# A gated delta-rule layer in 32 rounds: gating ahead of U, half an output quarter ahead of the first products, one batch's queries scaled before the last norm

### Which function is being tuned?

```python
q, k, v, z, b, a = projections of xn by W_qkvz, W_ba    # 16 q/k heads, 32 v heads of 128
q, k, v = silu(causal conv of 4 taps over each)
beta = sigmoid(b);  g = -exp(A_log) * softplus(a + dt_bias)
q = q / rms(q) / 128;  k = k / rms(k) / sqrt(128)
# chunks of C = 64 steps; g is cumulated inside a chunk
decay = tril(exp(g_i - g_j))
T = inverse(I + stril((k * beta) k^T * decay))
v_c = T (v * beta);  kcd = T (k * beta * exp(g))
for each chunk:
    attn = (q k^T) * decay
    v_new = v_c - kcd @ state
    out = (q * exp(g)) @ state + attn @ v_new
    state = state * exp(g_last) + (k * exp(g_last - g))^T @ v_new
h = norm_w * (out / rms(out)) * silu(z)
x = x + (h @ W_out^T) * silu(ffn(xn))
```

### What was edited?

- VectorE gates the third quarter (i = 2) before both halves of U instead of between them.
- TensorE does the products of batch 0 of output quarter t = 1 ahead of the first products of level 4; those of batch 1 stay in their old place between the two products of level 4. The waits and the opening of the bank go with the first half, the signal that the bank is filled with the second. In the last round nothing changes here.
- GpSimd scales the next queries of batch 0 before the norm of the last quarter instead of after it; those of batch 1 stay where they were.

```diff
--- before.py
+++ after.py
@@ -521,6 +521,8 @@
                 if R.before() is not None:
                     for t in range(1 if R.nxt else 3):
                         outputs(R, "out", R.before(), t)
+                    if R.nxt:
+                        outputs(R, "out", R.before(), 1, (0,))
                 for n, lv in enumerate(LEVELS):
                     pe.wait_ge(s["xs"], R.at(1 + 2 * n, 0, 4))
                     products([wait_open(pe, R, "p1", (lv, b)) for b in range(BB)], lv, True)
@@ -557,7 +559,7 @@
                         gate_up(f, f, 0, j, AHEAD[f])
                 if R.before() is not None:
                     for t in (OUT_AT if R.nxt else OUT_LAST).get((lv, half), ()):
-                        outputs(R, "out", R.before(), t)
+                        outputs(R, "out", R.before(), t, (1,) if t == 1 else (0, 1))
                 for i in Z_AT.get((lv, half), ()):
                     if i == 0:
                         pe.wait_ge(s["ld_wz"], R.h * 16 + 16)
@@ -665,17 +667,20 @@
                     m = pe.transpose(dst[:, u // 2, u % 2], on[:, i, u * P:(u + 1) * P], ident)
                 m.then_inc(filled, 1)
 
-            def outputs(R, kind, of, t):
-
-                if t == 0:
-                    pe.wait_ge(s["ld_wo"], of.h * 16 + 16)
-                pe.wait_ge(s["normed_o"], of.at(t + 1, 0, 4))
-                bank, filled = wait_open(pe, R, kind, t)
-                for b in range(BB):
+            def outputs(R, kind, of, t, batches=(0, 1)):
+
+                bank, filled = ps[R.use(kind, t)[0]], full[R.use(kind, t)[0]]
+                if 0 in batches:
+                    if t == 0:
+                        pe.wait_ge(s["ld_wo"], of.h * 16 + 16)
+                    pe.wait_ge(s["normed_o"], of.at(t + 1, 0, 4))
+                    wait_open(pe, R, kind, t)
+                for b in batches:
                     for a in range(RATIO):
                         m = pe.matmul(bank[:, b * D:(b + 1) * D], hT[:, t, a, 1 - b, :], w_o[:, a, :],
                                       start=(a == 0), stop=(a == RATIO - 1))
-                m.then_inc(filled, 1)
+                if 1 in batches:
+                    m.then_inc(filled, 1)
 
             for i in range(2):
                 proj(HEAD, i)
@@ -1073,6 +1078,8 @@
 
             def begin(R, last=None):
 
+                if last is not None:
+                    gated(last, 2)
                 dve.wait_ge(s["dec_pool"], R.at(0, 7, 7))
                 for i in range(2):
                     bank, _ = wait_full(dve, R, "kkq", i)
@@ -1080,8 +1087,6 @@
                     src = bank[:, :].rearrange("p (c t) -> p c t", t=P)[:, :, 0:C]
                     dve.tensor_tensor(U[:, :, c4, :], DB[:, :, c4, :], src.unsqueeze(1).broadcast_to([P, RATIO, 4, C]), ALU.mult
                                       ).then_inc(s["u_c"], 1)
-                    if i == 0 and last is not None:
-                        gated(last, 2)
                 dve.wait_ge(s["u_c"], R.at(2, 0, 2))
                 small_blocks(R)
 
@@ -1456,9 +1461,9 @@
                         with_beta(R, c - 3)
                 if R.nxt:
                     lengths(R)
+                    scale_q(R, 0)
                 norm(R, 3)
                 if R.nxt:
-                    scale_q(R, 0)
                     pool.wait_ge(s["base"], R.following().at(1, 0, 23))
                     scale_q(R, 1)
```

### What does the profiler show before the change?

The page is one execution under the profiler, slowest core; times in us unless marked ns, Lnnn a source line. Parts: engine busy times, 40 slices in busy tenths (PEclk is TensorE's granted clock), DMA queues, the critical chain, the costliest instruction groups (busy, mean ns, idle before and its releaser), DMA issues.

```text
span 2268.4 us, 75165 instructions
## 1 busy us (share of the span) xinstructions
PE 2126.9 (94%) x31952; PEld 1603.9 (71%) x31952; DVE 1624.3 (72%) x3083; ACT 1190.1 (52%) x2757; POOL 1671.5 (74%) x1774
## 2 busy tenths in 40 slices
PE   3799999999999999999999999999999999999998
PEld 2677777777777777777777777777777777776644
DVE  5777777777777777778777777777777777786322
ACT  2655555555555555655555555655555556554211
POOL 2778787878778778788877778888777887887200
PEclk8899999999999999999999999999999999999999
DMA  2211110111111101111111101111111101111100
GB/s 89 50 41 36 46 34 23 37 47 32 35 46 37 46 17 39 37 46 32 35 46 37 41 15 46 37 44 34 35 46 37 32 24 46 35 39 37 45 19 19
DMA packets 57485, 86.31 MB, mean 38 GB/s; under 512 B 7488, under 2 KB 30144, under 8 KB 57152
## 3 DMA queue, kind: packets, MB, share of 16 engines
q1 hardware_dynamic: 57152, 81.50, 14.4%
HBM read 76.92 MB, written 4.55 MB: 36 GB/s over the span
## 4 chain that ended last, share of the span: by engine, by line
PE 61%; DVE 23%; ACT 9%; issue 4%; POOL 2%; DMA 0%; DVEq 0%; POOLq 0%; SPq 0%; ACTq 0%
PE ps_p L676 9%; PE ps_two L452 8%; PE ps_two L425 5%; PE ps_state L425 5%; PE ps_p L613 4%; DVE terms L1121 3%; ACT qg L794 3%; PE ps_p L586 3%; PE ps_state L637 3%; PE ps_p L621 2%; DVE blocks L1092 2%; PE ps_p L452 2%; PE ps_p L734 2%; PE ps_p L487 2%; PE ps_p L482 2%
## 5 line engine op out<-in xcount | busy, mean ns | idle before, releaser
L1367 POOL TENSOR_TENSOR Sd<-St,el 128x512 f32<-128x512 f32 x192 | 201.3, 1048 | 239.0 <-DVEq L1261 239.0
L1406 POOL TENSOR_SCALAR Kg<-idx_s,lutb 128x134 f32<-128x134 int32 x480 | 355.9, 745 | 27.1
L1240 DVE TENSOR_SCALAR Vn<-ps_p,bR 128x128 f32<-128x128 f32 x512 | 168.3, 351 | 184.0 <-PE ps_p L586 108.3
L676 PE MATMUL ps_p<-w_o,hT 128*128 128x256 f32 x1000 | 278.1, 428 | 1.6 <-ACT V L830 1.6
L1019 DVE SCALAR_TENSOR_TENSOR cacc<-ps_state,cw,cacc 128x1022 f32<-128x1022 f32 (+2 forms) x192 | 244.2, 1272 | 8.7 <-ACT cacc L767 3.9
L1019 DVE SCALAR_TENSOR_TENSOR cacc<-ps_two,cw,cacc 128x1022 f32<-128x1022 f32 (+2 forms) x192 | 244.9, 1276 | 5.3 <-DVE cacc L1019 0.5
L425 PE MATMUL ps_state<-xnT,w_qkv 128*128 128x256 f32 x1024 | 234.8, 383 | 5.9 <-DVEq L1024 5.9
L425 PE MATMUL ps_two<-xnT,w_qkv 128*128 128x256 f32 x1024 | 236.2, 384 | 0.0
L676 PEld LDWEIGHTS ps_p<-w_o,hT 128*128 128x128 f32 x1000 | 206.9, 212 | 36.4 <-issue 2.8
L425 PEld LDWEIGHTS ps_state<-xnT,w_qkv 128*128 128x128 f32 x1024 | 194.1, 192 | 32.7 <-DVEq L1024 6.3
L425 PEld LDWEIGHTS ps_two<-xnT,w_qkv 128*128 128x128 f32 x1024 | 190.6, 191 | 24.9
(11 more groups left out here) (192 smaller groups left out, 5065.8 us busy)
## 6 DMA issues: line engine op xcount, KB each, us to landing
qg<-g_scratch SPq DMA_DIRECT2D x64, 512.0 KB, 6.1
g_st<-g_scratch SPq DMA_DIRECT2D x64, 256.0 KB, 8.4
w_qkv<-in_wqkvz SPq DMA_DIRECT2D x16, 512.0 KB, 3.9
w_z<-in_wqkvz SPq DMA_DIRECT2D x16, 256.0 KB, 3.2
w_o<-in_wout SPq DMA_DIRECT2D x16, 256.0 KB, 2.9
idx_s<-in_idx SPq DMA_DIRECT2D x32, 67.0 KB, 1.9
fw_scratch<-looked_up SPq DMA_DIRECT2D x32, 67.0 KB, 2.7
Kg<-in_x SPq DMA_DIRECT2D x2, 1024.0 KB, 5.7
```

The costliest lines, as they stand in the source:

```text
L676: m = pe.matmul(bank[:, b * D:(b + 1) * D], hT[:, t, a, 1 - b, :], w_o[:, a, :], start=(a == 0), stop=(a == RATIO - 1))
L1240: dve.tensor_scalar(Vn[:, cur, b], bank[:, 0:P], bR[:, R.par, b, c:c + 1], None, ALU.mult).then_inc(done, 1)
L1367: pool.tensor_tensor(Sd[:, :, :, :], St[:, c % 2, :, :, :], el[:, R.par, :, :, c].unsqueeze(3).broadcast_to([P, BB, RATIO, P]), ALU.mult). ...
L1406: m = pool.tensor_scalar(slots[k], idx_s[:, :], float(k), lutb[:, k:k + 1], ALU.is_equal, ALU.mult)
```

### How fast was the old version?

| | before |
|---|---|
| time, median of 3 runs | 2268.04 us (2266.7 to 2269.03) |
| the profiled execution | 2270.24 us, span 2268.4 us |
| TensorE busy | 2126.9 us (94%) |
| VectorE busy | 1624.3 us (72%) |
| ScalarE busy | 1190.1 us (52%) |
| GpSimd busy | 1671.5 us (74%) |
| chain that ended last | PE 61%, DVE 23%, ACT 9%, issue 4%, POOL 2% |

### What was predicted before the run?

The prediction took VectorE's chain to XW as the bound, with the taps close behind: gating 0.7 to 0.8 us plus scaling 0.35 us, about 1.05 us a round, times 31 is 33 us, giving 2235 us, range 2221 to 2249.

### What happened to the run time?

Faster: a run takes 3.9% less time than it did.

| | before | after |
|---|---|---|
| time, median | 2267.37 us (2265.0 to 2269.03, 4 runs) | 2178.35 us (2176.82 to 2179.08, 4 runs) |
| ratio to before | | 0.9607, 95% interval 0.9591 to 0.9624 |
| span of the profiled execution | 2268.4 us | 2176.4 us |
| mean granted TensorE clock | 0.973 | 0.992 |

The kernel became 89.0 us faster, 2.87 us for each of the 31 boundaries. I had forecast 33 us.

What follows compares the result with a forecast made beforehand.

Steps and rivals of the forecast that it cites:

- TensorE's wait for XW: At the 31 round boundaries TensorE waits for XW, 60.7 us in all, 1.9 us a round; the chain's earlier end counts.
- The gating fits into VectorE's idle time: Gating's 0.74 us moves into VectorE's 1.62 us idle before the first U; second U starts 0.7 to 0.8 us sooner.
- The step after U gets 0.35 us shorter: VectorE's step after U, 1.61 us in the median, gains 0.35 us a round once GpSimd's first scaling is over by then.
- The half output quarter: About 1.0 us of TensorE fills the rest of the 1.9 us wait; counted as little, since projections wait for VectorE's taps.
- The opposite case: If VectorE's taps do not bind the next projections, nearly all of the 1.9 us comes back: about 2210 us; no chance given.
- The sum of 33 us: The chain's 1.05 us sooner XW at each of 31 boundaries, little for the half quarter: 33 us, to 2235 us.
- The way to slower: Scaling overlaps gating and first U, stretching both by half a microsecond; chain 0.3 us later a round, about 2277 us; chance 0.02.

### Why the prediction gave the right sign and a third of the size

The change made the kernel 89.0 us faster, 2267.4 to 2178.4 us. I had forecast 33 us, 2235 us. In what follows XW is the tile whose half W VectorE's chain of small blocks makes last in a round, and TensorE's first products of level 4 wait for it; the taps are VectorE's convolution steps, which read the banks that TensorE's next projections write. The main causes, in order:

**The VectorE chain that ends in XW became 1.6 us shorter in each of 31 rounds, 50 us.** TensorE waits for XW, and VectorE's taps, which bound TensorE a little later, start right behind XW, so a round can shorten by what the chain does. Of the 1.6 us about 0.7 came from the gating leaving the place between the two U products, and 0.86 from the step after U (the sum of U's two halves, which reads SBUF twice), which fell from 1.61 to 0.75 us once GpSimd's query scaling no longer lay over it. With the scaling alone moved the full-clock rounds shrank from 62.91 to 62.13 us, and with the gating moved as well to 61.41 us.

**TensorE kept its full clock, 39 us.** Before, it sat idle 1.9 us ahead of the first products, and in 25 of 31 rounds (24 without the first, which is low in every run) the granted clock was then at 0.50, the level of 1.2 GHz; past the first round it fell 0.6 to 2.0 us after TensorE had gone on. These rounds took 64.46 us, the other six 62.91 us. After, the idle time is 0.2 us and the clock is 1.00 there in all rounds but the first. That the idle time did it is shown by the kernel in which TensorE merely repeated two products in that wait: 1 us more work a round, nothing else touched, and 2229.3 us instead of 2268.3, all rounds but the first at full clock. Two more kernels held it with about 1.0 us of idle time: the one with only the half quarter moved (2226.7 us) and the one with only the scaling moved, in which TensorE does no more work than before (2205.7 us). By the Trainium skill, "TensorE: Matmul & The Clock Gate", Part 1, "the default state is throttled, and activity releases the throttle". The trace agrees as far as it goes: the granted clock has the levels 0.50 and 1.00 alone, and it stays at 1.00 past the first round where the idle time ahead of the first products was cut to 1.04 us or less.

Point by point:

- *TensorE's wait for XW, 60.7 us, is what counts, and XW's chain decides it.* Right as far as it goes, but the wait was priced at its length alone. It fell by 49.5 us to 11.2 us, 26 us of which the half quarter merely filled, and the kernel gained 89 us.
- *The gating fits into VectorE's idle time, and the second U starts 0.7 to 0.8 us sooner.* Right in the whole change: from the first U's start to the step behind the second took 2.22 us before and 1.52 after. But I had counted it as a gain that stands alone. With the gating moved alone, GpSimd's four scalings ran in a row, a second step of the chain grew from 0.50 to 1.51 us, and the kernel gained only 9 us. The gating brings its 0.7 us only where the scaling is out of the way: on top of it, it was worth 24.6 us (2205.7 to 2181.1 us). The scaling does not need the gating: alone it gained 62.6 us.
- *The step after U gets 0.35 us shorter without GpSimd's scaling over it.* The mechanism was right, the size less than half: it was 0.86 us. I had taken the shortest of 32 instances, 1.21 us, as the undisturbed time (by which 1.61 - 1.21 is 0.40 us, and not 0.35). It was a disturbed one as well; undisturbed it takes 0.75 us, as long as the gating (0.74 us), which has the same operation and shape. This term alone is 31 times 0.5, or 16 us of the miss.
- *The half output quarter (about 1.0 us of TensorE) brings little, as the next projections wait for the banks that the taps still read.* Right for the whole change. The half quarter takes 1.13 us. Without it the changed kernel took 2181.1 us against 2180.0 with it, and with it the projections wait 0.6 us a round for the taps. The opposite case that I had named, nearly all of the 1.9 us back because the taps do not bind, did not occur, though its 2210 us lies nearer to the result than my forecast. Alone in the kernel before, the half quarter did bring 42 us, of which all but about 2 us came through the clock.
- *The sum of 33 us.* Here the step that failed was a term that I had put at nothing: what TensorE's idle time does to its clock behind it. The page showed a mean granted clock of 0.973 and "9" in nearly every slice, and I took it as full. I had also read the start of the next projections, 0.3 us behind the end of the taps, in one of the six rounds in which the clock did not fall, and so saw the taps as the only bound. In the 24 low rounds past the first the projections came 1.9 us after the taps had ended. This is 39 us of the miss.
- *The way to slower: scaling over gating and the first U stretches both.* It did not happen. The gating takes 743 ns in the median in both kernels, and one U product 0.69 us, also with the scaling over it.

The miss of 57 us (2235 to 2178 us) is thus 39 us of clock and 16 us of the mis-sized step; some 2 us stay unassigned.

### What carries over to other kernels?

Look at the granted clock in stretches of 2 us behind each repeated TensorE wait, not at its mean: here a mean of 0.973 hid 39 us. A wait of TensorE costs more than its length if the clock falls behind it, and filling it, even with useless products, can pay. Before using an instance of an instruction as the undisturbed time, compare it with another of the same operation and shape; and move GpSimd work away from VectorE steps that read two SBUF tensors, and look where it lands: moving the gating alone brought 9 us, as another step was held instead.

### What did the hardware show that I had not expected?

- GpSimd's scaling holds VectorE's steps with two SBUF inputs until it ends, instead of slowing them in proportion. Before, the step after U (L1092) started at 978.36 and took 1.62 us; less its own 0.75 us it began its work at 979.23, where the recorded pair of scalings ends at 979.42. With the gating alone it started at 972.59 and took 1.08 us, so began its work at 972.92, where the first of the four scalings (1.28 us in the median, from 971.84) ends at 973.12. Both times it begins 0.2 us ahead of the recorded end of a GpSimd operation, and spans of GpSimd are rough. In between two of them VectorE gets its turn, and GpSimd seems to wait then: the four in a row took 5.61 us, 0.5 us more than four times 1.28. The Trainium skill, "SBUF — State Buffer", section "SBUF: two separate sides", calls the shared port pair "an exclusive lock, not a bandwidth split"; the runs agree.
- What such an overlap costs depends on where the step falls in it. The step on by_block (L1098, 0.50 us) lies over GpSimd's second pair of scalings in the kernel before too, but starts at 981.12, 0.2 us ahead of the end of that pair's first (980.05 + 1.28 = 981.33), and is not longer for it. With the gating alone it started at 974.83, at the start of the third of the four scalings, and took 1.51 us. In the changed kernel it is back at the end of a scaling and takes 0.50 us.
- Steps with one input in PSUM are not held: U took 0.69 us under the scaling, as it did without it, and the gating 0.75 us.
- Past the first round, TensorE's clock fell in 24 of 30 rounds with 1.9 us of idle time, in 21 of 30 with 2.34 us (gating alone), and in none of 30 with 1.04 us or less. In the kernel before the fall came some 0.3 us later behind the end of the wait from round to round, from 0.6 to 2.0 us, and then a round had none. So the length of the idle time does not decide alone: in two profiles of the changed kernel TensorE waited 2.6 us for the last XW, and the clock fell behind it in one and stayed up in the other. What tells such cases apart is not shown by these runs.
